# Two attentions with q and k in float32, four heads to a tile, instead of stacks of bfloat16 parts

## What was changed

q, k and minus the maximum stay in float32. Each head gets 32 rows: 16 of q or k, one row for minus the maximum (against ones in k), one for the mask (against ones in q), the rest empty; four heads fill the 128 partitions of a tile. In the first layer the weights are widened to 32 columns a head on the chip, and the projections give q and k already turned; biases, ones and mask are added as they are copied from PSUM. In the second layer k comes already turned from memory in four more transfers, and q is turned with four heads to a transposition. A score product reads the 17 or 18 rows of its head; products of two heads (for the maxima) or two and four heads (keyed) are issued side by side, to different row groups and banks. The maxima of two heads are taken in one instruction, negated, turned in float32 and added into q. ScalarE instead of VectorE copies the value products. The order on TensorE is written out, the first inputs are loaded in another order, and eight instead of six rounds of the expert choice are accompanied by empty products.

```diff
-PRODUCTS = 6 * W
-ROWS = (PRODUCTS + 3, PRODUCTS)
+HW = 2 * W
+MAX_ROW, MASK_ROW = W, W + 1
+ROWS = (W + 2, W + 1)
...
-LAG = 6
...
+Q_BANK = (6, 6, 5, VM)
+K_BANK = (4, 5, VM, 4)
+B_HEADS = (2, 3, 0, 1, 6, 7, 4, 5, 8, 9, 10, 11, 12, 13, 14, 15)
+B_BANKS = (4, 5, 6, 4, 5, 6, 4, 5, 6, 4, 5, 0, 1, 2, 3, 6)
...
+            sp.dma_start(xs[:], x).then_inc(loaded["x"], 16)
+            sp.dma_start(wk_s[:], wk).then_inc(loaded["wk"], 16)
             sp.dma_start(ctxT_s[:], ctxT).then_inc(loaded["ctxT"], 16)
-            sp.dma_start(wk_s[:], wk).then_inc(loaded["wk"], 16)
-            sp.dma_start(xs[:], x).then_inc(loaded["x"], 16)
-            sp.dma_start(bk_s[:], bk.partition_broadcast(P)).then_inc(loaded["bk"], 16)
+            sp.dma_start(bqk_s[:], bqk).then_inc(loaded["bqk"], 16)
+            sp.dma_start(maski[0:1, :], mask).then_inc(loaded["mask"], 16)
             sp.dma_start(wq_s[:], wq).then_inc(loaded["wq"], 16)
-            sp.dma_start(maski[:], mask).then_inc(loaded["mask"], 16)
...
             for j in range(CHUNKS):
+                if j == 1:
+                    sp.wait_ge(const_pool, N_CONST_K1)
+                    for h in range(GH):
+                        sp.dma_start(k_t[1][HW * h:HW * h + W, :, :], keys1[h]).then_inc(loaded["keys1"], 16)
...
+            pool.wait_ge(loaded["mask"], 16)
+            chain.then(pool.tensor_copy(maskf[0:1, :], maski[0:1, :]))
+            pool.tensor_scalar(maskf[0:1, :], maskf[0:1, :], 10000.0, -10000.0, ALU.mult, ALU.add).then_inc(mask_in, 1)
             rstd(0)
...
-            pool.wait_ge(A[0]["kt_ps"], NG)
-            parts(pool, chain, 1, "k", ctx_s, rk, k_nat, K_PLACES, ALL_HEADS)
             rstd(1)
...
+            def take_q(layer, g):
                 a = A[layer]
+                act.wait_ge(a["q_ps"], g + 1)
+                if layer == 0:
+                    act.activation(q_t[:, g, :], place_of(Q_BANK[g]), ACT.Identity, bias=qk_bias[:, 0, g:g + 1], scale=SCALE)\
+                       .then_inc(a["q_ok"], 1)
+                else:
+                    act.activation(q_t[:, g, :], place_of(TURNED_Q[g]), ACT.Copy).then_inc(a["q_ok"], 1)
...
+            def take_values(layer, g):
                 a = A[layer]
+                act.wait_ge(a["pv_ps"], g + 1)
+                act.activation(o_t[:, g, :], bank(VM)[:, 0:S], ACT.Copy).then_inc(a["ot_ok"], 1)
...
+            act.activation(wk_w[:, :, :, 0:W], wk_s[:].rearrange("p d (h w) -> p d h w", w=W), ACT.Copy).then_inc(wide_k, 1)
...
+            def maxima(layer, p):
+
+                a, b, h = A[layer], 2 * p % GH, 2 * p % GH
+                m = minus_max[p // 2 % 2]
+                dve.wait_ge(a["a_ps"], p + 1)
+                if layer == 0:
+                    dve.tensor_reduce(m[:, :, h:h + 2, MAX_ROW], ps[:, b:b + 2, :].rearrange("p b (t k) -> p t b k", t=TT),
+                                      AX, ALU.max, negate=True).then_inc(a["mx_ok"], 1)
+                else:
+                    chain.add(dve.tensor_reduce(m[:, 0, h:h + 2, MAX_ROW], ps[:, b:b + 2, 0:P], AX, ALU.max, negate=True))
+                    dve.tensor_reduce(m[:, 1, h:h + 2, MAX_ROW], ps[:, b:b + 2, P:P + S], AX, ALU.max, negate=True)\
+                       .then_inc(a["mx_ok"], 1)
+
+            def subtract_maxima(layer, g):
                 a = A[layer]
+                dve.wait_ge(a["mm_ps"], g + 1)
+                dve.tensor_tensor(q_t[:, g, :], q_t[:, g, :], place_of(VM), ALU.add).then_inc(a["qm_ok"], 1)
...
+            def take_k(g):
+                dve.wait_ge(A[0]["k_ps"], g + 1)
+                dve.scalar_tensor_tensor(out=k_t[0][:, g, :], in0=place_of(K_BANK[g]), scalar=qk_bias[:, 1, g:g + 1],
+                                         in1=keys_mask[:], op0=ALU.add, op1=ALU.add).then_inc(A[0]["k_ok"], 1)
...
+            def score(layer, n, t):
+
+                j, g, rows = HW * (n % GH), n // GH, ROWS[layer]
+                k0, k1 = ((t * S, (t + 1) * S), (t * P, t * P + (t + 1) * P))[layer]
+                return pe.matmul(bank(n % GH)[:, k0:k1], q_t[j:j + rows, g, t * P:(t + 1) * P],
+                                 k_t[layer][j:j + rows, g, 0:k1 - k0], start=(layer == 0), stop=True, skip_group_check=True)
+
+            def score_by_key(layer, m, t):
+
+                n = B_HEADS[m]
+                j, g, rows, lo = HW * (n % GH), n // GH, ROWS[layer], layer * t * P
+                return pe.matmul(bank(B_BANKS[m])[:, t * S:t * S + S - lo], k_t[layer][j:j + rows, g, t * P:(t + 1) * P],
+                                 q_t[j:j + rows, g, lo:S], start=(layer == 0), stop=True, skip_group_check=True)
...
+            def scores(layer, pairs, keyed):
...
+                for t in range(TT * layer):
+                    for n in heads:
+                        hide_later_keys(n, t)
+                    for m in keyed:
+                        hide_earlier_queries(m, t)
+                for t in range(TT):
+                    for n in heads:
+                        last_a = score(layer, n, t)
+                    for m in keyed:
+                        last_b = score_by_key(layer, m, t)
...
+            turn_tokens(xn, bank).then_inc(xnT_ps[0], 1)
+            project_k(1)
+            pe.wait_ge(xnT0_act, 1)
+            pe.wait_ge(xnT0_dve, 1)
+            pe.wait_ge(wide_q, 1)
+            project_q(0)
+            project_k(2)
+            scores(0, (0, 1), ())
+            project_q(1)
+            scores(0, (2,), ())
+            project_k(3)
+            turn_maxima(0, 0)
+            scores(0, (3,), ())
+            project_q(2)
+            project_v()
+            scores(0, (4,), (0, 1))
+            project_q(3)
+            pe.wait_ge(v_ok, 1)
+            scores(0, (5,), (2, 3))
+            turn_maxima(0, 1)
+            values(0, 0)
+            scores(0, (6,), (4, 5))
+            scores(0, (7,), (6, 7))
+            turn_maxima(0, 2)
+            values(0, 1)
+            scores(0, (), (8, 9, 10, 11))
+            turn_maxima(0, 3)
+            turn_output(0, 0)
+            scores(0, (), (12, 13, 14, 15))
+            values(0, 2)
+            turn_output(0, 1)
+            turn_output(0, 2)
+            values(0, 3)
+            turn_output(0, 3)
...
-            turn_k(1, range(NG))
-            for n in rounds[2:]:
+            pe.wait_ge(const_pool, N_CONST)
+            for n in rounds:
                 pe.wait_ge(dve_step, n)
-                keep_warm(WARM_ROUND, SCORE_K[1])
+                keep_warm(WARM_ROUND, 5)
```

More of the change, by code:

```diff
@@ L198, in bank16 @@
             return ps[:, i, :].bitcast(BF16)
-        loaded = {n: sem(f"loaded_{n}") for n in ("x", "ctxT", "wk", "wv", "bk", "wq", "bias", "gains", "mask", "gate0", "ctx",
+        loaded = {n: sem(f"loaded_{n}") for n in ("x", "ctxT", "wk", "wv", "bqk", "wq", "bias", "gains", "mask", "gate0", "ctx", "keys1",
                                                   "gate1", "w2", "w1")}
@@ L243, in rows_of @@
[L243 to L262, removed]
@@ L266, in build_program @@
[L266 to L278, removed]
@@ L356, in _ @@
[L356 to L360, removed]
+            for m in minus_max:
+                const(pool.memset(m[:], 0.0))
@@ L361, in _ @@
+            const(pool.memset(q_nat[:], 0.0))
+            assert done[0] == N_CONST_K1, done[0]
+            pool.wait_ge(loaded["bias"], 16)
             pool.wait_ge(tg_ready, 1)
-            pool.tensor_scalar(bq_s[:], bq_s[:], SCALE, None, ALU.mult).then_inc(bias_ok, 1)
             pool.tensor_scalar(bv_s[:], bv_s[:], tg[:, 0:1], None, ALU.mult).then_inc(bias_ok, 1)
[L364 to L371, removed]
@@ L372, in _ @@
[L372 to L374 removed]
+            const(pool.memset(v_aug[1][:, :, :, W:W + 1], 1.0))
+            const(pool.memset(v_aug[1][:, :, :, W + 1:2 * W], 0.0))
             const(pool.memset(upper[:], 1.0))
@@ L413, in _ @@
         def _(act):
-            def turned_norm():
-                act.wait_ge(xnT_ps[0], 1)
-                act.activation(xnT[:], bank(SCORE_Q[0]).rearrange("p (a b) -> p a b", a=DT), ACT.Copy).then_inc(xnT_ok[0], 1)
             def table(func, n):
                 act.activation(scratch[n][:], half[:], func)
-            def copies(layer, what, src, rest, nat, places, cuts):
+            def take_q(layer, g):
                 a = A[layer]
-                _, (first, last), _, second, _ = places
-                for i, heads in enumerate(cuts):
-                    act.activation(rows_of(nat, heads)[:, :, first:last, :], reps(src, heads, last - first), ACT.Copy)\
-                       .then_inc(a[what + "_copied"], 1)
-                    act.wait_ge(a[what + "_r"], i + 1)
-                    act.activation(part(nat, second, heads), rest[:, heads], ACT.Copy).then_inc(a[what + "_copied"], 1)
@@ new lines, in take_q, with exponentials @@
+                act.wait_ge(a["q_ps"], g + 1)
[4 more added lines that the diff above has]
```

(247 more changed lines are left out.)

346 lines of the change are left out of this document (93 added, 253 removed).

## The computation

```python
def _L0_xattn_ref(x_q, x_k, x_v, mask, Wq, bq, Wk, bk, Wv, bv):   # H = 16 heads of W = 16
    q = _heads(x_q @ Wq.T + bq); k = _heads(x_k @ Wk.T + bk); v = _heads(x_v @ Wv.T + bv)
    scores = jnp.einsum('bhqw,bhkw->bhqk', q, k) / np.sqrt(W)
    scores = scores - 10000.0 * (1.0 - mask[:, None, None, :])
    h = jnp.einsum('bhqk,bhkw->bhqw', softmax(scores), v)

def _L1_xattn_ref(Q, K, V):                                        # no projections, causal
    scores = jnp.einsum('bhqd,bhkd->bhqk', q, k) * scale
    scores = jnp.where(causal_mask, scores, jnp.finfo(scores.dtype).min)
    out = jnp.einsum('bhqk,bhkd->bhqd', softmax(scores), v)

x = x + tanh(g_xattn[0]) * L0_xattn(layernorm(x), ctx, ctx, mask)
x = x + tanh(g_ffn[0])   * L0_ffn(layernorm(x))    # 8 experts choose 64 tokens each
x = x + tanh(g_xattn[1]) * L1_xattn(layernorm(x), ctx, ctx)
x = x + tanh(g_ffn[1])   * L1_ffn(layernorm(x))    # shared part + 8 experts, best 2
```

## The kernel as it stood

| | before |
|---|---|
| median of 3 runs | 188.47 us (188.17 to 189.33) |
| the profiled execution's own time | 188.29 us |
| its span, slowest core (others) | 186.6 us (182.8 to 186.3) |
| TensorE busy | 161.4 us (86%), 1126 products |
| VectorE / ScalarE / GpSimd busy | 94.4 / 64.0 / 37.2 us |
| granted TensorE clock, mean | 0.954 |
| bytes moved | 31.01 MB, mean 166 GB/s |
| chain that ended last, by engine | PE 65%, DVE 20%, DMA 4%, POOL 3%, ACT 3% |

### One profiled run, no edit

The page is one execution under the profiler, slowest core; times in us unless marked ns, Lnnn a source line. Parts: engine busy times, 40 slices in busy tenths (PEclk is TensorE's granted clock), DMA queues, the critical chain, the costliest instruction groups (busy, mean ns, idle before and its releaser), DMA issues.

```text
span 186.6 us, 2877 instructions; the slowest of 8 cores (182.8 to 186.6 us)
## 1 busy us (share of the span) xinstructions
PE 161.4 (86%) x1126; PEld 96.3 (52%) x1127; DVE 94.4 (51%) x247; ACT 64.0 (34%) x102; POOL 37.2 (20%) x57
## 2 busy tenths in 40 slices
PE   6876689998779999999999999889347999899993
PEld 1565646553374444453444445426245775389882
DVE  0469889727379502111021021177997556554874
ACT  2055536554083015022112203987031362154000
POOL 2179950000100300000000000016995000100000
PEclk9999699999958999999999999999995799999999
DMA  5859999999930009999999899400000000000000
GB/s 134 143 175 369 300 328 339 341 321 265 292 130 0 2 14 302 281 304 320 372 318 332 332 353 339 174 0 0 0 2 4 0 0 4 0 0 0 4 28 28
DMA packets 5341, 31.01 MB, mean 166 GB/s; under 512 B 1360, under 2 KB 2000, under 8 KB 3152
## 3 DMA queue, kind: packets, MB, share of 16 engines
q1 hardware_dynamic: 5328, 30.83, 51.8%
HBM read 30.56 MB, written 0.26 MB: 165 GB/s over the span
## 4 chain that ended last, share of the span: by engine, by line
PE 65%; DVE 20%; DMA 4%; POOL 3%; ACT 3%; issue 2%; SPq 1%; POOLq 0%; DVEq 0%; ACTq 0%
PE ps L999 15%; PE ps L1078 9%; PE ps L1023 8%; PE ps L783 4%; PE ps L770 4%; PE ps L858 4%; DMA maski<-in_mask 4%; PE ps L840 3%; PE ps L842 3%; DVE mx L567 3%; DVE mparts L579 3%; PE ps L1010 2%; PE ps L1030 2%; PE ps L976 2%; DVE mparts L578 2%
## 5 line engine op out<-in xcount | busy, mean ns | idle before, releaser
L999 PE MATMUL ps<-gu_s,k_t 128*64 128x512 f32 x128 | 30.5, 600 | 0.3 <-issue 0.3
L770 PE MATMUL ps<-zerosb 128*128 128x512 bf16 x87 | 25.8, 411 | 4.0 <-DVE zerosb L617 1.0
L457 ACT ACTIVATE probs<-ps 128x512 f32<-128x512 f32 (+1 forms) x32 | 17.2, 543 | 26.4 <-PE ps L844 18.0
L695 DVE TENSOR_TENSOR probs<-probs,ps 128x512 f32<-128x512 f32 x8 | 5.5, 687 | 34.2 <-PE ps L999 32.7
L338 POOL TENSOR_SCALAR rs<-mv 128x2 f32<-128x2 f32 x4 | 0.8, 192 | 101.1 <-DVE mv L542 101.1
L840 PE MATMUL ps<-q_t,k_t 99*128 99x256 bf16 (+1 forms) x64 | 16.5, 272 | 0.1
L770 PEld LDWEIGHTS ps<-zerosb 128*128 128x128 bf16 x87 | 7.9, 104 | 15.7 <-POOL rs L339 2.2
L842 PE MATMUL ps<-mT,head_row 128*128 128x256 bf16 x64 | 15.9, 271 | 0.0
L492 ACT ACTIVATE probs<-ps 128x512 f32<-128x512 f32 x8 | 4.8, 598 | 32.0 <-PE ps L999 32.0
L1023 PE MATMUL ps<-wd_s,probs 128*64 128x256 f32 x128 | 15.2, 381 | 0.0
L999 PEld LDWEIGHTS ps<-gu_s,k_t 128*64 128x64 f32 x128 | 8.3, 136 | 12.4 <-issue 11.7
(11 more groups left out here) (206 smaller groups left out, 300.8 us busy)
## 6 DMA issues: line engine op xcount, KB each, us to landing
gu_s<-in_gate_up SPq DMA_DIRECT2D x8, 2048.0 KB, 17.6
wd_s<-in_down SPq DMA_DIRECT2D x8, 1024.0 KB, 18.5
w_s<-in_w SPq DMA_DIRECT2D x1, 2048.0 KB, 12.4
wsi_s<-in_ws_in SPq DMA_DIRECT2D x1, 512.0 KB, 9.6
w_s<-in_w1s SPq DMA_DIRECT2D x1, 512.0 KB, 10.1
ctxT_s<-in_ctxT SPq DMA_DIRECT2D x1, 256.0 KB, 4.0
wk_s<-in_wk SPq DMA_DIRECT2D x1, 256.0 KB, 4.2
xs<-in_x SPq DMA_DIRECT2D x1, 256.0 KB, 5.0
```

Source lines behind the costliest of these rows:

```text
L457: act.activation(probs[g % 2][:, h, 0:width], bank(SCORE_K[h % 2])[:, 0:width], ACT.Exp).then_inc(a["p_ok"], 1)
L770: pe.matmul(bank(b).rearrange("p (a b) -> p a b", a=4), zerosb[:], bcast(zerosb[:], 1, 4), start=True, stop=True, skip_group_check=True)
L999: last = pe.matmul(bank(banks[j % 2])[64 * e:64 * e + 64, :], xin[:, d, 2 * pair + e, :], gu_s[j % GU_SLOTS][:, w, e, d, :], start=(d == 0 ...
```

## Forecast, written ahead of the run

The prediction took the kernel to be bound by chains of short steps around both attentions. Saving 11 us in each gave 188.5 - 11 - 11 = 166.5 us, with a range of 160 to 174.

## Measured

The edit cost 6.9% of the run time.

The kernel got slower: 201.72 us (201.15 to 202.25, 4 runs) against 188.58 us (4 runs), a ratio of 1.069 with a 95% interval of 1.064 to 1.074. The prediction was 166.5 us, with 160 to 174 as its range.

A forecast was written before the change was run, and what follows sets the result against it.

The forecast's parts named there:

- The first maximum at 13 us, from 24: Start of the first attention: without splits and bfloat16 turns, its first maximum starts at 13 us instead of 24.05.
- The first attention saves 11 us: First attention: maxima end near 28 us and tokens are ready near 35 instead of 45.90, 11 us saved.
- 256 float32 columns cost 0.25 us (8 products in 2.0): Price of a float32 product of 256 columns on TensorE, read from the profile before as 8 products in 2.0 us.
- the predicted 35: End of the first attention: its tokens were to be ready near 35 us, instead of 45.90.
- as priced (0.63 a head): Maxima of the first attention: 0.63 us a head, so 8 pairs take about 10 us.
- The second attention saves 11 us: Second attention, 34.6 us from normalised q to complete tokens: 13 us saved, less 2 for new waits.
- the split of the maxima: Second attention: this step goes, four together 7 us; one took 2.27 us beside GpSimd; its replacement should not be held up.
- Row groups overlap: Score products in both attentions: different row groups were expected to overlap, as value products in column groups do, 16 in 1.00 us.
- The named way to be slower, 193 us: Both attentions: serial row groups and half at the lower clock, 28 and 20 us of TensorE work become 42 and 30; slower, chance 0.03.
- the 16 us of its estimate: First attention, if row groups were serial: 64 products of 0.25 us make 16 us of TensorE, costing back some 6 us.

## Looking back

### Why the prediction was wrong

The change made the kernel 13 us slower, 201.7 against 188.6 us, where 22 us less were forecast. Two steps failed: the sum took every duration at the high clock, which was lost in both attentions, and it priced a float32 product at half of what it costs. The main cause is TensorE's clock. In both attentions it fell to its lower level (1.2 GHz, granted 0.50), from about 32 to 51 us and from 137 to 174 us on the slowest core, with TensorE busy for 83% and 87% of that. The score products read only the 18 or 17 rows that a head uses of its 32. With nothing changed but 32 rows for each product, the same instructions in the same order, the kernel took 190.5 us in its two faster runs, 11 us less (195.9 us in two others, in each of which one core still had a lower clock, 0.912); in the profiled execution the clock was 0.96 to 0.98 on most cores and the second attention took 31.1 us instead of 42.2. Two kernels with about the same added streaming time show the same from the other side: with empty products over all 128 rows the clock of a core was 0.95 to 0.99 and the time 205.2 us, with score products over 18 or 17 rows 0.78 to 0.81 and 236.2 us (a single run). What it is in the wider products that the clock answers to, beyond their rows, no run shows.

The Trainium skill, "TensorE: Matmul & The Clock Gate", section "What's actually happening", has the clock depend on how busy the array has been. The trace agrees on the two levels; as to busy, shares of 83 to 88% in the profile went with 1.2 GHz where the products had 17 or 18 rows, and 74% went with 2.4 GHz where they had 32. A busy share is not the same measure at both levels, since the lower clock itself lengthens the products; but from 18 to 32 us, at the high clock, both kernels show 11.24 busy us of 14, and then one fell for 19 us and the other did not.

Point by point:

- **The first maximum at 13 us, from 24.** It came at 16.3 us (median of the cores; 23.2 before). On the slowest core (17.5 us) the clock stood at 0.50 from 8 to 12 us, and the normalisation, 0.41 us for each of two instructions before, took 1.64 us for both beside GpSimd's new fills of memory. On the two cores where the second of these instructions took 2.40 us the first maximum came last, at 18.3 and 18.5 us, with the clock at 1.00. No run took either of the two away. The view is the timeline of the kernel after (start us, us, engine, line, operation):

```profile
9.11 0.71 POOL L299 TENSOR_TENSOR rs<-rs,half 128x2 f32<-128x2 f32 x1
9.77 0.15 POOL L316 MEMSET v_aug<- 128x32 f32 x1
9.83 0.50 POOL L317 MEMSET v_aug<- 128x480 f32 x1
9.86 1.64 DVE L489 TENSOR_SCALAR xn<-xs,mv,rs 128x256 f32<-128x256 f32 x2 [1.56 <-POOL rs L299]
10.27 1.09 POOL L319 MEMSET k_t<- 128x1024 f32 x1
```

- **The first attention saves 11 us.** It lost 7.1. About 5 us of the gap are the clock: with 32 rows it ended at 47.9 us instead of 53.0, still 2 us later than before (45.9). The other step that failed is the price of a product: "256 float32 columns cost 0.25 us (8 products in 2.0)". The 8 are records, and the code issues 4 products there (two tiles by two halves of the width), so that a product costs 0.50 us. A float32 product leaves two records, a bfloat16 one leaves one; the 1126 "products" in the table before the change count such records too. With the score products of the first attention in bfloat16 the same order of work ended it at 42.6 us: 5 to 6 us of the missing gain are float32's price. The Trainium skill, "FP8 and Floating Point Precision", section "TensorE Precision Notes", says that true float32 takes 4 passes through the array; this trace agrees roughly, with 1.10 us for a batch of 8 products in float32 and 0.33 us in bfloat16. Of the 7.6 us that are left to the predicted 35, 3 are the later first maximum. The maxima took 1.22 us for two heads, as priced (0.63 a head), and the last one ended near 32 us, 4 us later than forecast (28; with float32 products near 36.5); from there to complete tokens passed 10.5 us where 7 were forecast. What holds that last part was not isolated.

- **The second attention saves 11 us.** It lost 5.6; at the high clock it saved 5.5 (31.1 against 36.6 us). One part of the mechanism was right: the split of the maxima, held up for up to 2.27 us beside GpSimd, is gone, and the instruction in its place, which adds the turned maxima from PSUM into q, took 0.41 to 0.42 us all eight times, two of them while GpSimd prepared weights as before. But half of the forecast gain is missing even at the high clock. The score products are float32 here as well; what that costs in this attention was not measured, and the rest stays open.

- **Row groups overlap.** Right: 8 score products, two in each of four row groups, take 1.10 us, about what the two of one group take at 0.5 us each. The observation behind it, 16 value products in 1.00 us, was of 16 records and 8 products. The Trainium skill, "TensorE: Matmul & The Clock Gate", section "Part 3: Packing small matmuls — row/col tiling", says the same, and the trace agrees.

- **The named way to be slower, 193 us:** serial row groups, and half of both attentions at the lower clock. The serial part did not happen (it would also have cost twice the 16 us of its estimate, 64 products at 0.5 us). The clock did, for more than half of the time of the attentions on the slowest core, and every way to be slower together got 3% in the prediction. The sum took every duration at the clock of the rows of before. The chain before had score products of 96 and 99 rows and empty products of 128 rows among them; the change took out both, and that could be read from the diff. The mask products of the second attention and the value products, which read 128 rows, stayed, and did not hold the clock.

Sum as it came out: -11 forecast and +7.1 measured for the first attention, -11 and +5.6 for the second; 188.6 + 7.1 + 5.6 = 201.3 us, measured 201.7.

### What to carry to other kernels

Where products are cut down to a few rows each, price the stretch at both clock levels of TensorE, however busy it looks. Padding each product to its whole row group with zeros cost no time here (8 products took 1.10 us either way) and gave 11 of 13 us back in the better runs, 6 in the others. Before a duration is divided by a count of the profile, compare the count with the products that the code issues: in float32 it was twice as many. And where TensorE sets the pace, empty products hold the clock but cost their full length.

### What the runs showed of the hardware

- At equal instructions, 32 rows instead of 18 and 17 to a product, the added ones holding zeros on one side, raised a core's mean granted clock from 0.83 to 0.89 up to 0.955 to 0.981, and in a second execution to 0.919 to 0.981.
- The hold isn't firm: with 32 rows, one core of 8 took 36.2 us for the second attention in one execution, and two took 36.2 and 39.1 us in another, where most took 31.1.
- VectorE's normalisation of a tile, 0.41 us before, took up to 1.11 us on the slowest core, and 2.40 us on two others, while GpSimd filled memory. The Trainium skill, "SBUF — State Buffer", section "Who interferes with whom", tells of a pair of ports that VectorE and GpSimd take in turns, each for a whole instruction. The trace of the slowest core fits it: the second of the two instructions ended at 11.50 us, after the fill that began at 10.27 us and took 1.09 us.
